# Order of ACT's probability copy and exps in the first attention of a cross-attention, attention and mixture-of-experts kernel

### Which function is being tuned?

```python
xn = layer_norm(x, gamma_x, beta_x)            # x here is the context
ln = layer_norm(latents, gamma_l, beta_l)      # latents: layernorm(x)
q = (ln @ Wq).reshape(b, m, h, d)
k_x, v_x = split(xn @ Wkv);  k_l, v_l = split(ln @ Wkv)
k_x = rope_rotate_k(k_x)
k, v = concat(k_x, k_l), concat(v_x, v_l)      # 128 keys for each sequence
sim = einsum('bhid,bhjd->bhij', q * d ** -0.5, k)
attn = softmax(sim, axis=-1)
out = einsum('bhij,bhjd->bhid', attn, v)       # 64 queries x 128 keys
return out @ Wo
```

### What does the change do?

In even slots ACT's program copies the transposed probabilities of the slot before (`pT_copy_act`, L656) first and then runs the exps (L637) of the slot itself. Before, it was the other way round. Nothing else differs: the same instructions, buffers and waits. Odd slots, where VectorE makes the copy, are as they were.

```diff
             def slot(i, j):
                 s, g, jj = UN * i + j, 2 * i + j // GB, j % GB
+                if j % 2 == 0 and valid(s - 1, B):
+                    pT_copy_act(s - 1, 1)
                 if valid(s, B):
                     exps(s, j % 2)
-                if j % 2 == 0 and valid(s - 1, B):
-                    pT_copy_act(s - 1, 1)
                 if j % 2 == 1 and valid(g + 1, GROUPS):
                     q_copy(2 * (g + 1) + jj // 2, g + 1, (j // GB + 1) % 2, jj // 2)
```

### Where does the old version spend its time?

One profiled execution on the slowest core, in us unless ns is written; L12 is line 12 of the kernel. 1 busy time (PEld: TensorE's weight loads), 2 busy tenths in 40 slices (PEclk: granted clock), 3 DMA queues, 4 the chain that ended last, 5 costly groups with the idle time before them and its releaser, 6 DMA issues.

```text
span 716.8 us, 18456 instructions
## 1 busy us (share of the span) xinstructions
PE 595.7 (83%) x5667; PEld 466.8 (65%) x5668; DVE 469.9 (66%) x1287; ACT 367.2 (51%) x1082; POOL 371.1 (52%) x490
## 2 busy tenths in 40 slices
PE   2778888888888888898789999999999749888883
PEld 1566667667766766777655766766676536777772
DVE  1678768767787776776226888688796644554542
ACT  1255555655555556556515776576665403444441
POOL 4255554454545444453133766588785871333332
PEclk9999999999999999999899999999999959999997
DMA  5304434555534359960000000000000112222220
GB/s 173 148 16 179 155 112 116 154 154 154 153 106 113 97 148 264 283 166 1 2 1 2 1 4 2 1 17 32 17 32 17 53 66 78 71 77 59 70 60 9
DMA packets 46328, 60.26 MB, mean 84 GB/s; under 512 B 2612, under 2 KB 41783, under 8 KB 45760
## 3 DMA queue, kind: packets, MB, share of 16 engines
q1 hardware_dynamic: 43488, 53.23, 25.7%
q0 software_dynamic: 2784, 6.32, 2.5%
HBM read 18.23 MB, written 41.77 MB: 84 GB/s over the span
## 4 chain that ended last, share of the span: by engine, by line
PE 49%; DVE 18%; issue 11%; POOL 7%; DVEq 6%; ACT 5%; DMA 1%; SPq 0%; POOLq 0%; ACTq 0%
PE bank L1211 8%; PE bank L1202 7%; PE bank L1152 6%; PE bank L1183 5%; PE bank L1334 5%; DVEq L385 5%; ACT pr L637 3%; PE bank L1280 3%; PE bank L1290 3%; PE bank L1304 2%; PE bank L1192 2%; DVE nmax L825 2%; POOL pr L511 2%; DVE nmax L921 2%; DVE kk_all L1088 2%
## 5 line engine op out<-in xcount | busy, mean ns | idle before, releaser
L637 ACT ACTIVATE pr<-bank,nmax 128x128 f32<-128x128 f32 x256 | 90.5, 369 | 39.4 <-DVE nmax L825 39.4
L1202 PE MATMUL bank<-prT,kvu 128*128 128x256 f32 x256 | 70.9, 400 | 47.5 <-ACT prT L656 46.9
L1152 PE MATMUL bank<-kvT,pw 128*128 128x256 f32 x384 | 102.0, 391 | 2.3 <-ACT qbd_all L645 1.4
L1202 PEld LDWEIGHTS bank<-prT,kvu 128*128 128x128 f32 x256 | 46.6, 193 | 65.3 <-ACT prT L656 59.3
L845 DVE TENSOR_TENSOR rs<-bank,cst 32x512 f32<-32x512 f32 x128 | 87.9, 687 | 1.7
L511 POOL TENSOR_TENSOR pr<-pr,rsum 128x512 f32<-128x512 f32 x64 | 66.6, 1040 | 31.3 <-DVE rsum L853 31.3
L505 POOL TENSOR_TENSOR kk_all<-rc,rs 128x512 f32<-128x512 f32 x32 | 40.6, 1269 | 77.5 <-DVE rs L845 77.5
L825 DVE TENSOR_REDUCE nmax<-bank 128x4 f32<-128x512 f32 x64 | 43.7, 683 | 56.3 <-PE bank L1183 56.2
L616 POOL DMA_INDIRECT out<-qbd_all,ids x39 | 38.3, 983 | 78.0 <-DVE qbd_all L1101 75.1
L1152 PEld LDWEIGHTS bank<-kvT,pw 128*128 128x128 f32 x384 | 70.2, 196 | 11.7 <-ACT qbd_all L645 2.4
L665 ACT ACTIVATE uT<-bank 128x512 f32<-128x512 f32 x64 | 38.3, 598 | 54.9 <-PE bank L1202 54.9
(11 more groups left out here) (150 smaller groups left out, 1342.2 us busy)
## 6 DMA issues: line engine op xcount, KB each, us to landing
sorted_rows<-fillb SPq DMA_DIRECT2D x14, 2441.5 KB, 11.8
kvraw<-kv_rows SPq DMA_DIRECT2D x16, 256.0 KB, 2.8
qbd_all<-sorted_rows SPq DMA_DIRECT2D x27, 128.5 KB, 2.1
x<-x_tiles SPq DMA_DIRECT2D x1, 2048.0 KB, 7.5
w1s<-moe_w SPq DMA_DIRECT2D x1, 2048.0 KB, 7.3
w2s<-moe_w SPq DMA_DIRECT2D x1, 2048.0 KB, 11.8
kk_all<-sorted_rows SPq DMA_DIRECT2D x12, 128.5 KB, 2.1
rowb<-rows SPq DMA_DIRECT2D x1, 1024.0 KB, 7.6
```

The costliest lines, as they stand in the source:

```text
L637: last = act.activation(pr[q][:, p * P:(p + 1) * P], bS[q][:, p * P:(p + 1) * P], ACT.Exp, bias=nmax[q][:, p:p + 1], accum_out=esum[q][:, ...
L1152: last = pe.matmul(out[:, a * GB * S:(a + 1) * GB * S], w[:, p * P:(p + 1) * P], kv.rearrange("p (b k) -> p b k", b=GB)[:, :, first:first ...
L1202: last = pe.matmul(uv[:, :, c, :], group(kvu[par], 2 * u + c), pv[:, :, c, :], start=True, stop=True)
```

### What were the times without the change?

| | |
|---|---|
| median of 3 runs | 719.4 us (718.61 to 721.8) |
| the profiled execution | 718.58 us, span 716.8 us |
| granted TensorE clock, whole span | 0.969 |
| busy: PE, DVE, ACT, POOL | 83%, 66%, 51%, 52% |
| PE waits for ACT's copy ahead of L1202, 29 times between 40 and 340 us | 41.7 us |
| PE busy from 240 to 340 us | 84.66 us of 100 |

### What happened to the run time?

The edit cost 0.94% of the run time.

The kernel became slower: 725.76 us as the median (723.31 to 728.3) against 719.12 us before (717.57 to 726.28), a ratio of 1.0094 with a 95% interval of 1.0068 to 1.0121. The profiled execution took 726.17 us with a span of 724.3 us; before it was 718.58 us and 716.8 us. The intervals compare fast executions alone; in the kernel before, those near 726 us at a mean granted clock of about 0.957 mostly count as slow. With all nine of each kept, the two medians give 1.0092.

A forecast was written before the change was run, and what follows sets the result against it. The prediction took TensorE as nearly full in the first attention, with 44 us of gaps on paper nearly all given back. It summed 719.4 less 1 to 2 us to 718.2 us, range 712 to 724.

The forecast's parts named there:

- the wait for ACT's copy goes and is given back at once: First attention: TensorE's 1.39 us wait vanishes, exps run 0.35 us later; about 0.1 us gained per pair without layer-norm work, times 16.
- the layer-norm pair gains nothing: First attention, pairs with layer-norm work: TensorE's wait for GpSimd's normalised probabilities grows by what the first wait loses; gain nothing.
- a moved wait costs nothing: First attention: idle time moved to a later TensorE wait was given no cost in the sum, only nearly all gain given back.
- The sum: Whole kernel: 719.4 us less 1 to 2 us, giving 718.2 us.
- a stage which the change doesn't touch stays as it is: Second attention: not mentioned in the prediction, which gave it no term in the sum.
- The case for slower: First attention: exps held up 0.6 us, chain through VectorE 0.3 us more in 16 pairs: 724 us; slower by over 0.5%: 0.16.

### Why was the prediction right about the waits and wrong about the time?

The main cause of the slower kernel, outright: TensorE's clock, which was at its lower level for some 70 us of the trace after and 45 us of the one before. Copying first in the first slot of each group joined TensorE's waits there into one of about 1.9 us (it was 1.39 us and 0.31 us at two places), and the clock fell behind some of these waits. In the second attention, which was not touched, it stayed low for 17.1 us instead of 3.4 us, and this is the larger part of the loss; how the change brings it on is not shown. With the same order of ACT and throw-away matmuls in these waits of both attentions the kernel took 716.9 us, not 725.8 us.

**That the wait for ACT's copy goes and is given back at once: right.** The prediction said that the 1.39 us ahead of the value matmuls would vanish, but that the exps would run 0.35 us later and take VectorE's copy of the odd slot with them, which leaves about 0.1 us in a pair without layer-norm work. Measured: exps 2.22 us behind the start of the scores instead of 1.90 us, so 0.32 us later; VectorE's copy became the last to come (TensorE waits 0.29 us for it); a wait of 0.73 us for the normalised probabilities of the same slot, which the prediction did not have, lies ahead of it and costs nothing more; the pair took 10.20 us for 10.26 us. The gain is 0.06 us in each of 15 pairs, 0.9 us where 1 to 2 us were forecast.

**That the layer-norm pair gains nothing: right at full clock.** The prediction said that GpSimd, busy with a power for the layer norm until it can normalise, ends TensorE's wait for the normalised probabilities, so that it grows by what the other loses. It went from 0.31 us to 1.91 us, and between 60 and 340 us such pairs kept their 10.35 to 10.48 us wherever the clock was full.

**That a moved wait costs nothing: wrong, and this is the step that failed.** The sum had no term for the clock. It took the durations of the matmuls as they were before and moved the idle time between them. Three pairs of the first attention met the low clock and took 11.30, 12.11 and 12.11 us instead of 9.50, 10.48 and 10.46 us, 5.1 us in all; the two of 12.11 us, 3.3 us together, came behind a wait of 1.91 us, while the first pair of the stage also varied under the old order. Between 60 and 340 us, all three traces with this wait left as it is have one or two pairs at low clock, and the six others (old order, copy first in the third slot alone, or the wait filled) have none. With the copy first in the third slot of each group alone the kernel took 718.0 us. With the copy first in the first slot alone it took 726.4 us.

**That a stage which the change doesn't touch stays as it is: wrong, though only as a silent assumption.** 5.3 us arose in the second attention, at one stretch of low clock, and 2.8 us in the first; the two spans differ by 7.5 us. The low clock of the second attention begins behind a wait for VectorE that is nearly the same in both kernels (1.47 us and 1.56 us). With throw-away matmuls in that wait and in two more of its kind, the old order took 720.6 us and never more than 721.3 us, and the new order 720.4 us: the difference of 6.6 us between the two orders was gone. So most of the measured loss passes through this stage.

**The case for slower came near the time and not the reason.** It gave 724 us for exps held up by the full 0.6 us and a longer chain through VectorE. No pair at full clock became longer by more than 0.01 us, and three matmuls added to each group in the first attention made the changed kernel 4.3 us faster in the median (721.5 us, with half of the times at 715.6 to 719.5 us and half at 723.5 to 725.5 us); a longer chain would not have given way to added work.

The granted clock in the traces shows two levels only, 1.00 and 0.50, and in the pairs and slots named here the low one starts behind waits of TensorE. The Trainium skill, in "TensorE: Matmul & The Clock Gate", Part 1: The HAM clock gate, says the same: the clock is set by how busy TensorE has been of late, at one of two levels. It adds that the monitor runs free and is not reset when a kernel starts. This would explain why the same wait of 1.8 to 1.9 us, 13 times between 60 and 340 us, cost the clock in two pairs only, and at other places in another execution (at 81 and 248 us in the changed kernel, at 122 us with the first slot alone changed); the traces agree with it, and no run here isolates it.

What stays open. Why the low clock lasted 3.4 us in some executions and 17 to 20 us in others, while TensorE was busy for 10.00 of 10 us within it, is not settled. Nor is it why the changed kernel met the long stretch in nearly all of its executions, if the granted clock of 0.952 to 0.957 in each of them is read so (only one has a trace), and the kernel before seldom (1 of 9, 5 of 19 and 2 of 29 of its times lie above 723 us). That its second attention starts 2.3 us later may be enough: with the old order and that stage delayed the median was 726.5 us, but the times ran from 720.4 to 731.8 us and the only trace is that of the shortest. Finally, the first attention's own share in the median: throw-away matmuls in its wait gave 3.5 us when the second attention had them too, yet the two orders with such matmuls in the second attention only stood 0.1 us apart. The old order with throw-away matmuls in the first attention was not run. The traces of the old order have low clock at the start and the end of that stage, which those with the matmuls there lack, so part of the 3.5 us may come from there and not from the wait that the change made.

### What carries over to other kernels?

Where the profile shows idle time of TensorE, ask where it goes if it is not removed: several short waits that are joined into one long wait at about the same total can lower the clock, and then the matmuls behind it pay. Before an instruction is moved ahead of another on a helper engine, follow what it delays to the next wait of the bottleneck; if the sum is near nothing, ask what the clock will do; a few throw-away matmuls in the longest wait are a quick test of it. Where the times of one kernel fall into two groups, as here, look at all of them and not only at the median. Compare pairs or slots at full clock first, and read the loss of untouched stages from the row of the granted clock.

### What did the hardware show that was not expected?

- The clock fell behind single waits of 1.2 to 2.0 us, and in the second attention behind waits of 0.7 to 0.8 us too (0.75 us in the kernel with both attentions filled), yet 11 of 13 waits of 1.8 to 1.9 us in the changed kernel left it at full speed. The low stretches in the two attentions were 3.4, 6.8, 17.1 and 20.5 us long, and a pair of slots with layer-norm work lost 1.65 us to one of 3.4 us.
- Adding work made the kernel faster: with three matmuls in each group but the last, whose result nobody uses, the trace has no low clock in the first attention, and the changed kernel went from 725.8 to 721.5 us.
- A stretch of low clock can last while TensorE is never idle: from 460 to 470 us it was busy for 10.00 us at a granted clock of 0.50.
